# The transposes of x move from TensorE to VectorE, and the chunks and the loads are placed anew

**Trace summary.** One profiled execution on the slowest core, in us unless ns is written; L12 is line 12 of the kernel. 1 busy time (PEld: TensorE's weight loads), 2 busy tenths in 40 slices (PEclk: granted clock), 3 DMA queues, 4 the chain that ended last, 5 costly groups with the idle time before them and its releaser, 6 DMA issues.

```text
span 497.3 us, 7057 instructions
## 1 busy us (share of the span) xinstructions
PE 420.2 (85%) x2304; PEld 220.9 (44%) x2304; DVE 292.0 (59%) x454; ACT 286.3 (58%) x915; POOL 314.5 (63%) x324
## 2 busy tenths in 40 slices
PE   0043578798778899899999999999999999999967
PEld 0001133343333255455554545555546555565556
DVE  3342537666677777667666767857666865756000
ACT  1002066658545577566776666677677664667742
POOL 4777777777777777777777777777777774000000
PEclk9998599979988899999999999999999999999979
DMA  8573778888788898888888888888788887760000
GB/s 241 116 201 85 189 205 249 218 230 239 208 211 233 225 257 225 229 233 241 226 223 244 227 238 246 242 229 238 230 241 225 256 230 216 243 221 3 0 1 0
DMA packets 43931, 99.64 MB, mean 200 GB/s; under 512 B 9803, under 2 KB 21973, under 8 KB 43766
## 3 DMA queue, kind: packets, MB, share of 16 engines
q1 hardware_dynamic: 32002, 90.37, 61.6%
q0 software_dynamic: 10240, 5.26, 8.3%
q10 hardware_dynamic: 1652, 3.56, 2.6%
HBM read 90.76 MB, written 8.39 MB: 199 GB/s over the span
## 4 chain that ended last, share of the span: by engine, by line
POOL 47%; PE 28%; issue 15%; DMA 4%; ACT 3%; SPq 1%; DVE 0%; ACTq 0%
POOL gath L160 47%; PE bank_H L336 12%; PE bank_C L336 10%; PE bank_G L336 5%; DMA xh<-xs_d 2%; DMA gath<-in_table,ids_sb 1%; PE bank_T L343 1%; ACT gq L235 1%; ACT pq L235 1%; SPq L182 1%; DMA base_sb<-in_base 1%; PE bank_X L351 1%; ACT xblk L235 0%; ACT top L235 0%; ACT hx L235 0%
## 5 line engine op out<-in xcount | busy, mean ns | idle before, releaser
L160 POOL DMA_INDIRECT gath<-in_table,ids_sb x320 | 314.3, 982 | 102.2 <-issue 97.2
L212 DVE TENSOR_TENSOR z<-op 117x512 f32<-117x512 f32 x448 | 281.7, 695 | 156.5 <-issue 102.1
L336 PE MATMUL bank_H<-z,w1s 117*64 117x512 f32 x896 | 230.4, 638 | 62.6 <-DVE z L212 62.1
L336 PEld LDWEIGHTS bank_H<-z,w1s 117*64 117x64 f32 x896 | 56.5, 141 | 166.2 <-issue 102.8
L336 PEld LDWEIGHTS bank_G<-xblk,hx 128*103 128x103 f32 x512 | 68.7, 171 | 51.8 <-issue 34.9
L235 ACT ACTIVATE hx<-bank_T 128x512 f32<-128x512 f32 x32 | 19.3, 602 | 118.1 <-PE bank_T L343 108.3
L336 PE MATMUL bank_G<-xblk,hx 128*103 128x156 f32 x512 | 85.2, 310 | 0.9 <-ACT hx L235 0.7
L235 ACT ACTIVATE gq<-bank_G 39x156 f32<-39x156 f32 (+5 forms) x288 | 80.3, 279 | 3.3
L235 ACT ACTIVATE xblk<-bank_X 32x156 f32<-32x156 f32 x256 | 74.3, 290 | 2.2
L235 ACT ACTIVATE pq<-bank_G 64x240 f32<-64x240 f32 (+1 forms) x192 | 64.5, 336 | 6.6 <-PE bank_G L336 2.5
L336 PE MATMUL bank_C<-pq,w2f 128*128 128x256 f32 (+1 forms) x200 | 38.5, 350 | 2.4 <-ACT gq L235 2.4
(11 more groups left out here) (19 smaller groups left out, 70.2 us busy)
## 6 DMA issues: line engine op xcount, KB each, us to landing
op<-xs_d SPq DMA_DIRECT2D x160, 468.0 KB
gath<-in_table,ids_sb POOLq DMA_INDIRECT x320
xh<-xs_d SPq DMA_DIRECT2D x32, 156.0 KB
xs_d<-gath SPq DMA_DIRECT2D x32, 140.0 KB
xs_d<-gath SPq DMA_DIRECT2D x32, 100.0 KB
w2f<-in_w ACTq DMA_DIRECT2D x1, 1280.0 KB, 8.9
wt_sb<-in_wt ACTq DMA_DIRECT2D x1, 512.0 KB, 11.5
xs_d<-gath SPq DMA_DIRECT2D x32, 15.0 KB
```

Of the source, the lines that this page charges most:

```text
L160: pool.indirect_dma_start(out=gath[:, k % NG, j, :], out_offset=None, in_=table, in_offset=bass.IndirectOffsetOnAxis(ap=ids_sb[:, k, j:j + ...
L212: nc.vector.tensor_tensor(z[:, n, cols], op[:, k % NO, a, cols], op[:, k % NO, b, cols], ALU.mult).then_inc(s_z, 1)
L336: return nc.tensor.matmul(dst, lhsT, rhs, start=first, stop=last)
```

**Timings so far.**

- time, median of 3: 500.1 us (499.76 to 500.56)
- the profiled execution, its span: 499.06 us, 497.3 us
- TensorE matmul, weight load: 420.2 us (85%), 220.9 us (44%)
- VectorE, ScalarE: 292.0 us (59%), 286.3 us (58%)
- GpSimd: 314.5 us (63%)
- granted TensorE clock, mean: 0.955

**Task.**

```python
# BATCH = 1024 samples, 39 fields, 32 values each
e = jnp.stack([tbl_f[ids[:, f]] for f in range(39)], axis=1)      # (B, 39, 32)
def cin(h0, h, W):                                                 # W as (39, Fi, K)
    return jnp.einsum('bid,bjd,ijk->bkd', h0, h, W)
conv1 = cin(e, e, W1)                                              # K = 128
hidden1, final1 = conv1[:, :64, :], conv1[:, 64:, :]
conv2 = cin(e, hidden1, W2)                                        # K = 128
z = jnp.sum(jnp.concatenate([final1, conv2], axis=1), axis=2)      # (B, 192)
h = jnp.concatenate([z, dense_ctx], axis=1)                        # (B, 208)
h = jnp.maximum(h @ W_top1 + b_top1, 0.0)                          # 512
h = jnp.maximum(h @ W_top2 + b_top2, 0.0)                          # 256
y = h @ W_top3
```

**Modification.** The transposes of x on TensorE and their PSUM bank are gone. Two loads (`xg`) bring x, with the repeated rows behind it, as 1 KB rows onto 128 partitions, and two VectorE instructions a group transpose it in 32x32 blocks straight into `hx`; the order of the samples in a group is changed to suit, and TensorE reads `z` and ScalarE writes `h_sb` in that order. ScalarE fills `xblk` from `hx` with four copies, behind the pair-sum copies instead of ahead of them. The chunks and the groups at whose ends their pieces run are new, and from group 28 on the loads of a group are issued ahead of the writes of the next.

```diff
+            def lanes_x(k, b):
+                return bass.AP(xs_d.tensor, (k * XROWS + b * XB) * COLS, [[COLS // G4, G4], [COLS, XB], [1, COLS // G4]])
...
-                if k > 0 and k + 1 < NK:
+                if 0 < k < LAST_TURNS:
                     write_rows(sp, k + 1)
...
-                sp.dma_start(xh[:, k % NO, :], xs_d[k, 0:F, :].rearrange("f (h c) -> f h c", h=2)).then_inc(s_xh[k % NO], 16)
-                if k == 0:
-                    write_rows(sp, 1)
+                for b in range(2):
+                    sp.dma_start(xg[:, k % NO, b, :], lanes_x(k, b)).then_inc(s_xg[k % NO], 16)
+                if k == 0 or LAST_TURNS <= k < NK - 1:
+                    write_rows(sp, k + 1)
...
+                dve.wait_ge(s_xg[k % NO], 32 * (k // NO + 1))
+                if k >= 2:
+                    dve.wait_ge(s_pg, NF * (k - 1))
+                for b in range(2):
+                    last = nc.vector.transpose(hx[:, k % 2, :, HID + b * XB:HID + (b + 1) * XB],
+                                               xg[:, k % NO, b, :].rearrange("p (t c) -> p t c", c=XB))
+                last.then_inc(s_xt, 1)
...
-                copy(h_sb[:, :], bank_H[k % 2][:, :]).then_inc(s_h, 1)
+                copy(h_sb[:, :].rearrange("p (t g d) -> p g t d", t=TH, g=G4),
+                     bank_H[k % 2][:, :].rearrange("p (g t d) -> p g t d", t=TH, g=G4)).then_inc(s_h, 1)
...
-                src = bank_X[:, 0:TH * XH].rearrange("p (t f h) -> p t f h", t=TH, h=2)
-                for h in range(2):
-                    tiles = slice(h * TH, (h + 1) * TH)
-                    copy(hx[:, k % 2, tiles, HID:HXW], src[:, :, :, h])
-                    for g in range(G4):
-                        part = slice(g * D, (g + 1) * D)
-                        last = copy(xblk[part, k % 2, tiles, g, :], src[part, :, :, h])
+                for g in range(G4):
+                    part = slice(g * D, (g + 1) * D)
+                    last = copy(xblk[part, k % 2, :, g, :], hx[part, k % 2, :, HID:HXW])
...
             for k in range(NK + 1):
                 if k > 0:
                     copy_hidden(k - 1)
                     copy_hiddenT(k - 1)
+                if k == NK:
+                    behind(NK)
+                if k > 0:
+                    copy_pg(k - 1)
                 if k < NK:
                     place_x(k)
-                if k > 0:
-                    copy_pg(k - 1)
-                behind(k)
+                    behind(k)
             behind(NK + 1)
...
-            def transpose_x(k):
-                pe.wait_ge(s_xh[k % NO], 16 * (k // NO + 1))
-                if k > 0:
-                    pe.wait_ge(s_xc, k)
-                for t in range(TH):
-                    last = nc.tensor.transpose(bank_X[:, t * XH:(t + 1) * XH], xh[:, k % NO, t * P:(t + 1) * P], ident_f[0:XH, 0:XH])
-                last.then_inc(s_xt, 1)
...
+                    zh = z[:, n, :].rearrange("p (g h c) -> p h g c", g=G4, h=2)
                     for h in range(2):
-                        last = matmul(bank_H[k % 2][64 * h:64 * h + HID, :], w1s[:, n, :], z[:, n, h * HALF:(h + 1) * HALF],
+                        last = matmul(bank_H[k % 2][64 * h:64 * h + HID, :], w1s[:, n, :], zh[:, h, :, :],
...
-FRESH = [(0, 1), (2,), (), (3,), (), (), (4,)]
+FRESH = [(0, 1, 2), (), (), (3,), (), (), (4,)]
...
-CHUNKS = [(0, 8), (8, 16), (16, 24), (24, 28), (28, 32)]
-CONV2_AT = [
-    [(9, 0, 5), (10, 5, 10), (11, 10, 15), (12, 15, 20)],
-    [(17, 0, 5), (18, 5, 10), (19, 10, 15), (20, 15, 20)],
-    [(25, 0, 10), (26, 10, 20)],
-    [(29, 0, 20)],
-    [(33, 0, 20)],
-]
-CONV2_ENDS = [12, 20, 26, 29, 33]
-FINAL1_AT = [13, 21, 27, 30, 33]
-MLP1_AT = [14, 22, 27, 30, 33]
-MLP2_AT = [15, 23, 28, 31, 33]
+PAIRS = [(0, 4), (4, 8), (8, 16), (16, 24), (24, 28), (28, 32)]
+TOPS = PAIRS
+LAST_TURNS = 28
+CONV2_AT = [[(5, 0, 20)], [(9, 0, 20)], [(17, 0, 10), (18, 10, 20)], [(25, 0, 10), (26, 10, 20)], [(29, 0, 20)], [(33, 0, 20)]]
+CONV2_ENDS = [at[-1][0] for at in CONV2_AT]
+FINAL1_AT = [6, 10, 19, 27, 30, 33]
+MLP1_AT = [6, 10, 19, 27, 30, 33]
+MLP2_AT = [7, 11, 20, 28, 33, 33]
```

More of the change, by code:

```diff
@@ L35, in build @@
     PL = len(SHIFTS)
-    XH = 2 * F
+    XB = 32
     HXW = HID + F
@@ L45, in build, with conv2_count, mlp_count @@
     RING = 16
-    CHUNKS = [(0, 8), (8, 16), (16, 24), (24, 28), (28, 32)]
-    NM = 2 + MC1 + MC2 + 1
+    NM = MC1 + MC2 + 1
+    def conv2_count(c):
+        return 2 * c + NM * sum(b <= PAIRS[c][0] for a, b in TOPS)
+    def mlp_count(c):
+        return 2 * sum(b <= TOPS[c][1] for a, b in PAIRS) + NM * c
     NG, NX, NO = 4, 4, 2
@@ L88, in build @@
         op = sb("op", [ROWS, NO, PL, COLS])
-        xh = sb("xh", [XH, NO, HALF])
+        xg = sb("xg", [P, NO, 2, COLS // G4])
         z = sb("z", [ROWS, NP, COLS])
         h_sb = sb("h_sb", [P, HALF])
-        hx = sb("hx", [P, 2, TILES, HXW])
+        hx = sb("hx", [P, 2, TILES, HID + 2 * XB])
         xblk = sb("xblk", [P, 2, TILES, G4, F])
@@ L105, in build @@
         bank_T = pb("bank_T")
-        bank_X = pb("bank_X")
         bank_G = [pb("bank_G0"), pb("bank_G1")]
@@ L122, in build @@
         s_op = [[sem(f"s_op{n}_{i}") for i in range(PL)] for n in range(NO)]
-        s_xh = [sem(f"s_xh{n}") for n in range(NO)]
+        s_xg = [sem(f"s_xg{n}") for n in range(NO)]
         s_z = sem("s_z")
@@ L138, in in_chunk, with in_top @@
         def in_chunk(c):
-            a, b = CHUNKS[c]
-            return (a % RING) * G, (b - a) * G
+            a, b = PAIRS[c]
+            top = max(a0 for a0, b0 in TOPS if a0 <= a)
+            return (a % RING) * G, (b - a) * G, a * G, (a - top) * G
+        def in_top(c):
+            a, b = TOPS[c]
+            return a * G, (b - a) * G
         def write_rows(engine, k):
@@ L184, in _ @@
                     sp.wait_ge(s_xt, k - NO + 1)
-                sp.dma_start(xh[:, k % NO, :], xs_d[k, 0:F, :].rearrange("f (h c) -> f h c", h=2)).then_inc(s_xh[k % NO], 16)
-                if k == 0:
-                    write_rows(sp, 1)
-            sp.wait_ge(s_fc, NM * len(CHUNKS))
+                for b in range(2):
+                    sp.dma_start(xg[:, k % NO, b, :], lanes_x(k, b)).then_inc(s_xg[k % NO], 16)
+                if k == 0 or LAST_TURNS <= k < NK - 1:
+                    write_rows(sp, k + 1)
+            sp.wait_ge(s_fc, 2 * len(PAIRS) + NM * len(TOPS))
             sp.dma_start(out.rearrange("b o -> o b"), y_sb).then_inc(s_out, 16)
@@ L213, in _ @@
                                                 ALU.mult).then_inc(s_z, 1)
-                if k == 6:
+                dve.wait_ge(s_xg[k % NO], 32 * (k // NO + 1))
[5 more added lines that the diff above has]
+                last.then_inc(s_xt, 1)
+                if k == 2:
                     dve.wait_ge(s_w1f, 32)
@@ L270, in copy_pg @@
                     if j == 0:
-                        for c, (a, b) in enumerate(CHUNKS):
+                        for c, (a, b) in enumerate(PAIRS):
                             if a <= k - RING < b:
-                                act.wait_ge(s_fin, NM * c + 2)
+                                act.wait_ge(s_fin, conv2_count(c) + 2)
                     src = bank_G[(NF * k + j) % 2][:, 0:(t1 - t0) * G4 * F].rearrange("p (s f) -> p f s", f=F)
@@ L280, in copy_pg, with finished @@
                     last.then_inc(s_pgc, 1)
-            def finished(c, n):
-                act.wait_ge(s_fin, NM * c + n + 1)
+            def finished(n):
+                act.wait_ge(s_fin, n + 1)
                 return bank_C[n % 2]
             def end_conv2(c):
-                at, n = in_chunk(c)
-                copy(c2_sb[:, 0:n], finished(c, 0)[0:K2, 0:n]).then_inc(s_fc, 1)
+                _, n, _, place = in_chunk(c)
+                copy(c2_sb[:, place:place + n], finished(conv2_count(c))[0:K2, 0:n]).then_inc(s_fc, 1)
             def end_final1(c):
-                at, n = in_chunk(c)
-                col = CHUNKS[c][0] * G
-                b = finished(c, 1)
+                _, n, col, _ = in_chunk(c)
+                b = finished(conv2_count(c) + 1)
                 copy(f1_sb[0:FIN1, col:col + n // 2], b[0:FIN1, 0:n // 2])
@@ L297, in end_mlp1 @@
             def end_mlp1(c):
-                at, n = in_chunk(c)
+                col, n = in_top(c)
                 if c == 0:
@@ L301, in end_mlp1 @@
                 for m in range(MC1):
-                    nc.scalar.activation(r1[:, m, 0:n], finished(c, 2 + m)[:, 0:n], ACT.Relu, bias=bt1_sb[:, m:m + 1]).then_inc(s_fc, 1)
+                    nc.scalar.activation(r1[:, m, 0:n], finished(mlp_count(c) + m)[:, 0:n], ACT.Relu, bias=bt1_sb[:, m:m + 1]).then_inc(s_fc, 1)
             def end_mlp2(c):
-                at, n = in_chunk(c)
-                col = CHUNKS[c][0] * G
+                col, n = in_top(c)
                 for m in range(MC2):
-                    nc.scalar.activation(r2[:, m, 0:n], finished(c, 2 + MC1 + m)[:, 0:n], ACT.Relu, bias=bt2_sb[:, m:m + 1]).then_inc(s_fc, 1)
```

(77 more changed lines are left out.)

**Effect.** The edit cost 6.4% of the run time.

The change makes the kernel slower: 532.39 us (median of 4, 531.17 to 534.34) against 500.33 us for the kernel before on the same chip, a ratio of 1.0641 with a 95% interval of 1.0601 to 1.068. The profiled execution took 531.89 us, its span is 530.1 us, and the mean granted clock of TensorE fell from 0.955 to 0.923.

A forecast was written before the change was run, and what follows sets the result against it. GpSimd's gathers were to pace the first two thirds, TensorE the chain from group 22 on. Terms 2.5 + 4 + 0.5 - 2 - 0 to 1, about 4.5 us off 500.1, gave 495.5 us, between 490.5 and 500.

The forecast's parts named there:

- A busier DMA may bring operands up to 1 us later: The x load grows from 156 to 256 KB in shorter rows; later operands were to cost 0 to 1 us.
- ScalarE's new place for x costs 2 us over groups 27 to 30: ScalarE's four x copies, now ahead of the copies top layers wait for, were allowed 2 us more.
- Gathers set the pace for two thirds, and the change leaves that alone: GpSimd's ten gathers, 12.5 us a group, feed the first two thirds of the kernel; no change there.
- Without the x transposes 0.36 us less a group: On TensorE, removing the x transposes saves 0.36 us a group, about 2.5 us over seven groups.
- TensorE reaches group 25 an estimated 4 us sooner, as the top layers leave groups 22 and 23: Top layers of groups 8 to 16 go to 19 and 20; TensorE starts group 25 4 us sooner.
- Moving top layers out of group 31 gains 0.5 us at the end: Moving top layers of groups 24 to 28 saves about 1.5 us before the last transposes, costs 1 us after.
- VectorE's transposes, under a microsecond, fit into its idle time: VectorE's new transposes of x, under a microsecond a group, were to fit into its idle time.
- The strongest way to slower: Longer x loads and VectorE's transposes delay operands while TensorE waits for ScalarE before top layers: 503 us; slower 0.14.

**Why the prediction was wrong.**

The prediction was 495.5 us, faster, with 500 us as the upper end; the change made it 532.4 us, slower by 6.4%. The main cause is the shape of the new x loads. Their source in HBM starts with a dimension of 4. With the same 256 KB in the same 1 KB rows, loaded over a dimension of 32 instead, the changed kernel took 508.0 us, a ratio to the kernel before of 1.0135 instead of 1.0641: about 25 of the 32 us. The time that SyncE needs to issue the next group's first two writes, which stand behind the x loads, went from about 7 us back to 0.76 us. Added to the kernel before, where nothing else was altered, the loads with the leading 4 made it 552.7 us and the same bytes over 32 made it 530.0 us, again about 23 us apart.

Point by point:

- *A busier DMA may bring operands up to 1 us later.* This is the step that failed: the prediction put 0 to 1 us on it. I costed the x load by its bytes and row length and never looked at the order of the dimensions of its source, which stood in the diff. The start of group 25 came 27.5 us late (399.16 instead of 371.66 us). Even a well-shaped load was under-costed: 256 KB more a group, in four more loads over 32, cost the kernel before 5.4%, about 27 us. In the changed kernel with its loads over 32, 96 KB less a group gained 0.4 points, within the intervals, while ScalarE's order was still in the way; what they would gain with that order put back first wasn't tried.
- *ScalarE's new place for x costs 2 us over groups 27 to 30.* Right in kind, a term too small. The wait ahead of the top layers of group 30 grew from 0.55 to 2.21 us, as forecast, but I left out the groups without top layers. There, once the x loads were spread over 32 and trimmed to 40 of their 64 rows, the 1.9 us of copies stood between the pair sums and the copy of the hidden rows, TensorE waited 1.29 us, and a group took 10.88 us. Putting ScalarE's order back on top of that took the ratio to the kernel before from 1.0097 to 0.9922, 1.75 points, about 9 us.
- *Gathers set the pace for two thirds, and the change leaves that alone.* The gathers stayed at 970 ns each, but in the changed kernel they no longer set the pace: 22% of the chain that ended last, before 47%.
- *Without the x transposes 0.36 us less a group.* Nearly: with both faults undone (the loads spread and trimmed, ScalarE's order back) a group without top layers took 9.52 us, before 9.79 us, 0.27 us less.
- *TensorE reaches group 25 an estimated 4 us sooner, as the top layers leave groups 22 and 23.* It didn't, even with both faults undone: 372.37 us against 371.59 us in the timeline before. Work that was moved from groups 22 and 23 to 19 and 20 was not saved. With it, TensorE started group 22 at 343.81 us, before at 332.67 us, and at 9.52 us a group it had just caught up at group 25; it had no wait of over 0.65 us from 283 to 372 us. Nor was there room to gain: the planes of group 25 landed at 370.41 us, where a wait of VectorE's of 4.08 us for them ended. I had taken the gathers to leave 4 us there, and they left less than 2.
- *Moving top layers out of group 31 gains 0.5 us at the end.* With both faults undone, the way from the start of group 31 to the end took 35.1 us (462.40 to 497.5), before 37.2 us (460.05 to 497.3), more than forecast.
- *VectorE's transposes, under a microsecond, fit into its idle time.* Right in the changed kernel: 0.83 us a group, and VectorE waited for operands all the same. With ScalarE's order back it no longer holds as it stands: ScalarE's copies of x waited for the transposes (68.3 us in 17 waits), the pair sums stood behind them, and TensorE waited for those 15.8 us in ten waits from 60 to 345 us, where it had no such wait before. How much of that reached the end isn't shown, as the gathers held 56% of that run's chain.
- *The strongest way to slower.* It named the longer x loads, VectorE's transposes and TensorE's wait for ScalarE, with 503 us for them together, and slower had a chance of 0.14. The first and the last were the right places, but the shape of the loads alone was worth 25 us.

In ratio to the kernel before, step by step: 1.0641 as changed, 1.0135 with the loads spread, 1.0097 with fewer rows, 0.9922 with ScalarE's order back. Each step was measured on top of the last, so another order might share the points out otherwise. What is left of the change without the two faults, 0.8%, is near the 0.9% that was forecast, but that is luck: the largest term, 4 us at group 25, didn't come. The profiled execution of that run took 499.3 us, no less than the 499.1 us of the kernel before, so its rows don't show where the 0.8% lies.

**What to carry to other kernels.**

Cost a transfer by its access pattern, not by its bytes: look at the first dimension of both sides, as one with a small first dimension can hold up all transfers issued behind it on the same queue, here for 25 us of 532. An issue that takes microseconds where its like takes under one (7 us against 0.75 us), while the mean DMA share falls (0.89 to 0.79), was the sign of it in this profile. When work moves behind other work on an engine that seems half idle (ScalarE was busy for 58%), follow one whole round of who waits for it, not only the places that wait already.

**What the runs showed of the hardware.**

- A transfer's issue can take about ten times its usual time: 0.75 us before, 7.26 us after at 266 us, for the same two writes on SyncE's queue, behind x loads with a leading 4. The time shows as the issue itself: at 280.61 us it begins right behind the issue of the x loads.
- Issued on ScalarE's queue instead, those x loads left SyncE's writes at 1.10 us, but landed so late that VectorE waited 182.8 us for them and the kernel took 556.5 to 581.3 us. In that place a second queue was no cure; the wait for the writes ahead of these loads also stood in ScalarE's own program, so the run doesn't show the queue by itself.
- With a mean DMA share of 0.89 (250 to 300 us) the kernel before had little room for more transfers: 8.4 MB more (108.05 instead of 99.64 MB), in four more loads a group over 32, made it about 27 us slower, and in the same stretch the share stayed at 0.89 and the rate went from 235 to 225 GB/s.
- TensorE's granted clock was lower where it waited more: 0.86 on the mean from 250 to 300 us, partly at 1.2 GHz, where TensorE was busy for 39.9 of 50 us, against 1.00, 2.4 GHz throughout, before at 48.5 of 50 us. Behind a wait of 3.21 us, the first twelve matmuls of group 25 took 5.39 us; in the run with both faults undone they took 2.91 us there, without a wait.
